# Top-k attention: the scaled row maxima move from VectorE to GpSimd, and ScalarE's copy of the turned weights moves ahead of the next exponentials

## The chip, the cores and the metric

One Trainium2 chip, one program on all 8 of its cores (two dies of four). A batch of 2 is split 4 cores to a batch element; each core works on its own, with no exchange. The metric is device time in microseconds of the slowest core. A profile is taken of one execution, on the slowest core of it.

## The reference

Four transformer layers of a diffusion model run one after the other on x (2 x 1024 x 256, fp32), with 16 heads of 16 channels: self-attention, cross-attention to a context of 154 rows, windowed attention, **top-k cross-attention**, another cross-attention, self-attention, cross-attention, with layer norms, modulations and MLPs between. The part that is changed is the top-k cross-attention of layer L1:

```
q = (h @ w_q + b_q).reshape(B, L, H, D)          # L = 1024, H = 16, D = 16
k, v from ctx @ w_kv + b_kv                       # 154 rows
scores = einsum('bqhd,bkhd->bhqk', q, k) / sqrt(D)
top_s, top_i = top_k(scores, 16)                  # of 154
attn = softmax(top_s)
o = einsum('bhqk,bhqkd->bqhd', attn, v gathered by top_i)
```

The kernel never gathers. It takes exp of all 154 scores less the row's maximum, and subtracts exp of the same row in which the 16 largest have been struck out (set to -3e38). What is left is the softmax numerator of the 16 largest alone, zero elsewhere; it is multiplied with all of v, and a column of ones beside v gives the row sums.

## The kernel before

The kernel goes through 8 token stages (projections, layer norms, MLPs) with an attention stage after each of the first 7. Engines have their programs written out by hand, each in a fixed order, with semaphores between them. The top-k stage is the fourth attention stage.

It has 8 halves p (4 groups of four heads, two halves of 512 queries), and each half has 8 tiles k, so 64 tiles n = 8p + k. A tile is 128 queries of two heads: 128 x 308 scores. Two tiles make one block of 128 queries with four heads, and tiles alternate between two sets of buffers. For each tile:

- **TensorE** `scores` (L1613): two products into PSUM bank PS_MAX + k % 2. It waits for the strikes and for the first exponentials of tile n - 2 (`max_done`, `all_exp_ready`).
- **VectorE** `strike` (L1952 to L1966): MAX8 gives the 8 largest of each head, MATCH_REPLACE8 strikes them, MAX8 and MATCH_REPLACE8 again give and strike the next 8. Each MATCH_REPLACE8 stands as two rows in a trace, a MATCH_VALUE_LOAD and the replacing itself. Between the two first strikes stands L1957, the small 128 x 2 product neg_top = -SCALE * maximum. A strike begins when the second exponentials of tile n - 2 are done (`weight_ready`).
- **ScalarE** `all_exponentials` (L1781, two instructions): exp of all scores with neg_top as the bias. `rest_exponentials` (L1790, two instructions): exp of the struck row.
- **GpSimd** L1285: the difference of the two, the weights. It also does the splitting of the stage's last query chunk into bf16 parts in tiles 4 to 9 (L639, L642, L645), and in the last tiles one piece each of gating weights and biases of the next token stage (L1213, L1218, L1225).
- **TensorE** `turn` (L1630, L1631): four transposes of the weights into PSUM.
- **ScalarE**, once for two tiles: `turned_copy` (L1799, 128 x 512) and `rest_copy` (L1807, 26 x 512) bring the turned weights of a block to SBUF.
- **TensorE** `pv` (L1643, L1646): 8 products with v and 8 with the rest of v.

ScalarE's order before is, for an even k: rest_copy of the block before last, rest_exponentials(k - 1), all_exponentials(k); for an odd k: rest_exponentials(k - 1), all_exponentials(k), turned_copy. The block that turned_copy takes at an odd k is that of tiles k - 3 and k - 2; it waits on `turn_full` for the turn of tile k - 2. In every half there are also `raw` (L1688, one copy), `final` (L1699, two copies), `turn_raw` (L1565, four transposes), `turn_norm` (L1573) and VectorE's `normalise` (L1846, L1848), which bring the output of an earlier half to its place.

TensorE's order in step k is: scores(k + 2), turn(k - 1), turn_raw at k = 5, pv at even k, turn_norm at k = 0. It is in order too, so turn(k - 1) stands behind scores(k + 2), which waits for all_exponentials(k).

Of the kernel before, what the change touches and what calls it, by code (L numbers as in the profile page):

```python
# [281 lines left out]
def build_program(nc, ins, out):  # L282
# [3 lines left out]
    with ctx:  # L286
        def sb(name, shape, dt=F32):
            return ctx.enter_context(nc.sbuf_tensor(name, shape, dt))
# [31 lines left out]
        branch_bias, branch_gate = sb("branch_bias", [P, 2, D]), sb("branch_gate", [P, 2, D])  # L320
        ones_row = sb("ones_row", [2, HG * SP], BF16)
        minus_half = sb("minus_half", [P, 4])

        WBYTES = (28 * 1024, 20 * 1024)
        weights = [sb(f"weights{i}", [P, WBYTES[i] // 4]) for i in range(2)]
# [17 lines left out]
        def bf(ap):  # L343
# [114 lines left out]
        top_ready, weight_ready, prob_ready, turn_full, turned = (  # L458
            sem(n) for n in ("top_ready", "weight_ready", "prob_ready", "turn_full", "turned"))
        turned_rest, all_exp_ready = sem("turned_rest"), sem("all_exp_ready")  # L460
        neg_top_ready = sem("neg_top_ready")
        max_link = sem("max_link")
        topk_link, topk_hold = sem("topk_link"), sem("topk_hold")
# [798 lines left out]
        def pool_attention(pool, s):  # L1262
            a = ATTENTION[s]
            if s == 0:
                pool_modulations(pool)
            pieces = gating_pieces(s + 1)
            if a[0] != "topk":
                if late_split(s):
                    for m in range(KT):
                        pool_split(pool, late_split(s), m)  # L1270
                for piece in pieces:
                    pool_gating(pool, s + 1, piece)
                return
            first_gating = halves(a) * 8 - 2 - len(pieces)
            for p in range(halves(a)):
                for k in range(8):
                    n = p * 8 + k
                    if 0 <= n - first_gating < len(pieces):
                        pool_gating(pool, s + 1, pieces[n - first_gating])
                    if TOPK_LATE_SPLIT <= n < TOPK_LATE_SPLIT + KT * PARTS:  # L1280
                        pool_split(pool, late_split(s), *divmod(n - TOPK_LATE_SPLIT, PARTS))
                    if n >= 2:
                        pool.wait_ge(turn_full, base(s, "topk") * 8 + n - 1)
                    pool.wait_ge(weight_ready, base(s, "topk") * 8 + n + 1)
                    nc.gpsimd.tensor_tensor(tk_prob(k % 2), tk_exp(k % 2), tk_rest[k % 2], ALU.subtract).then_inc(prob_ready, 1)  # L1285
# [482 lines left out]
        def act_topk(act, s, raw, final):  # L1768
            a = ATTENTION[s]
            tb = base(s, "topk")  # L1770
            HV = halves(a)

            def all_exponentials(p, k):
                n = p * 8 + k
                b2 = k % 2
                act.wait_ge(neg_top_ready, tb * 8 + n + 1)
                if n >= 2:
                    act.wait_ge(prob_ready, tb * 8 + n - 1)
                act.wait_ge(max_done, base(s, "max") + n + 1)
                for b in range(2):  # L1780
                    last = nc.scalar.activation(tk_exp(b2)[:, b, :], ps[:, PS_MAX + b2, b * S:(b + 1) * S], ACT.Exp,  # L1781
                                                bias=neg_top[b2][:, b:b + 1], scale=SCALE)
                last.then_inc(all_exp_ready, 1)

            def rest_exponentials(p, k):
                n = p * 8 + k
                b2 = k % 2
                act.wait_ge(top_ready, tb * 16 + 2 * n + 2)
                for b in range(2):
                    last = nc.scalar.activation(tk_rest[b2][:, b, :], tk_left(b2)[:, b, :], ACT.Exp,  # L1790
                                                bias=neg_top[b2][:, b:b + 1], scale=SCALE)
                last.then_inc(weight_ready, 1)

            def turned_copy(p, t):
                m = p * 4 + t
                act.wait_ge(turn_full, tb * 8 + 2 * (m + 1))
                if m >= 2:
                    act.wait_ge(pv_done, base(s, "pv") + m - 1)
                nc.scalar.activation(turned_main(t % 2), ps[:, PS_EXP + t % 2, :].rearrange("p (j t) -> p j t", j=HG), ACT.Copy)\  # L1799
                    .then_inc(turned, 1)  # L1800

            def rest_copy(p, t):
                m = p * 4 + t
                act.wait_ge(turn_full, tb * 8 + 2 * (m + 1))
                if m >= 2:
                    act.wait_ge(pv_done, base(s, "pv") + m - 1)
                nc.scalar.activation(turned_last(t % 2), ps[0:SR, PS_EXP + 2 + t % 2, :].rearrange("p (j t) -> p j t", j=HG), ACT.Copy)\  # L1807
                    .then_inc(turned_rest, 1)

            for p in range(HV):  # L1810
                for k in range(8):
                    if k % 2 == 0 and k >= 4:
                        rest_copy(p, k // 2 - 2)
                    elif k % 2 == 0 and p:
                        rest_copy(p - 1, k // 2 + 2)
                    if k:
                        rest_exponentials(p, k - 1)
                    elif p:
                        rest_exponentials(p - 1, 7)
                    all_exponentials(p, k)  # L1820
                    if k % 2 == 1 and k >= 3:
                        turned_copy(p, k // 2 - 1)
                    if k == 1 and p:
                        turned_copy(p - 1, 3)
                    if k == 4 and p:
                        raw(p - 1)
                    if k == 2 and p >= 2:
                        final(p - 2)
            rest_exponentials(HV - 1, 7)
            final(HV - 2)  # L1830
            rest_copy(HV - 1, 2)
            turned_copy(HV - 1, 3)
            rest_copy(HV - 1, 3)
            raw(HV - 1)
            final(HV - 1)
# [97 lines left out]
        def dve_topk(dve, s, normalise):  # L1933
            a = ATTENTION[s]
            mb, tb = base(s, "max"), base(s, "topk")

            def strike(p, k):
                n = p * 8 + k
                b2 = k % 2
                at = tb * 40 + n * 5  # L1940
                scores = [ps[:, PS_MAX + b2, b * S:(b + 1) * S] for b in range(2)]
                left = [tk_left(b2)[:, b, :] for b in range(2)]

                def hold(sem_, value):

                    dve.wait_ge(sem_, value)
                    dve.sem_inc(topk_hold, 1)

                if n >= 2:
                    hold(weight_ready, tb * 8 + n - 1)  # L1950
                hold(max_full, mb + n + 1)
                nc.vector.max(top1[b2][:, 0, :], scores[0]).then_inc(topk_link, 1)  # L1952
                nc.vector.max(top1[b2][:, 1, :], scores[1]).then_inc(top_ready, 1)
                hold(topk_link, at + 1)
                nc.vector.match_replace(left[0], top1[b2][:, 0, :], scores[0], BIG).then_inc(topk_link, 1)
                hold(top_ready, tb * 16 + 2 * n + 1)
                nc.vector.tensor_scalar(neg_top[b2], top1[b2][:, :, 0], -SCALE, None, ALU.mult).then_inc(neg_top_ready, 1)  # L1957
                nc.vector.match_replace(left[1], top1[b2][:, 1, :], scores[1], BIG).then_inc(max_done, 1)  # L1958
                hold(topk_link, at + 2)
                nc.vector.max(top2[b2][:, 0, :], left[0]).then_inc(topk_link, 1)  # L1960
                hold(max_done, mb + n + 1)
                nc.vector.max(top2[b2][:, 1, :], left[1]).then_inc(topk_link, 1)
                hold(topk_link, at + 3)
                nc.vector.match_replace(left[0], top2[b2][:, 0, :], left[0], BIG).then_inc(topk_link, 1)
                hold(topk_link, at + 4)
                nc.vector.match_replace(left[1], top2[b2][:, 1, :], left[1], BIG).then_inc(top_ready, 1)  # L1966

            for p in range(halves(a)):
                for k in range(8):
                    strike(p, k)  # L1970
                    if k == 7 and p:
                        normalise(p - 1)
            normalise(halves(a) - 1)
# [47 lines left out]
        def _(pool):  # L2021
            nc.gpsimd.memset(ones_row.bitcast(F32)[:, :], ONE_BF16_TWICE).then_inc(ones_row_ready, 1)
            nc.gpsimd.memset(ident[:, :], 0.0).then_inc(pool_link, 1)
            nc.gpsimd.memset(minus_half[:, :], -0.5).then_inc(pool_link, 1)
            pool.wait_ge(pool_link, 2)
            nc.gpsimd.affine_select(out=ident[:, :], in_=ident[:, :], compare_op=ALU.not_equal, fill=1.0, base=0,
                                    pattern=[[-1, P]], channel_multiplier=1).then_inc(pool_link, 1)
# [310 lines left out]
```

## Time and profile before

| what | value |
|---|---|
| times of three runs | 1053.27, 1054.10, 1111.24 us (median 1054.1) |
| the profiled execution's own time | 1047.18 us |
| its span on the slowest core (core 5) | 1045.0 us |
| spans of the other cores | 1033.8 to 1042.2 us |
| mean granted TensorE clock, core 5 | 0.868 of full speed |
| busy: PE, DVE, ACT, POOL | 84%, 62%, 51%, 25% of the span |
| top-k stage, first to last MAX8 of a tile | 542.6 to 688.8 us |

Busy shares are means over stages with different limits; the top-k stage is about a seventh of the span, and in it the order is another one than in the whole.

### The profile page before, as it was taken

The page shows a single profiled execution, that of the slowest core. Times are in us where ns is not written, and L with a number is a line of the kernel's source. Part 1 is how long each engine was busy: PE and PEld are TensorE (multiplying, and loading weights), DVE is VectorE, ACT ScalarE, POOL GpSimd, SP SyncE. Part 2 cuts the span into 40 slices and gives each one's busy share as a digit, 9 for nine tenths or more (in the row PEclk, how much of TensorE's full clock was granted, in tenths as well). Part 3 has the DMA queues.
Part 4 walks back from the last instruction along what each step waited for, and adds up shares of the span by engine and source line. Part 5 has one row for each costly group of instructions (what it writes and reads, how often), then busy time and mean ns, then how long its engine had stood idle before and what let it go on. Part 6 is the DMA issues. An engine that isn't in the chain of part 4 may idle for free.

```text
span 1045.0 us, 15803 instructions; the slowest of 8 cores (1033.8 to 1045.0 us)
## 1 busy us (share of the span) xinstructions
PE 882.4 (84%) x5152; PEld 442.1 (42%) x5152; DVE 651.9 (62%) x1916; ACT 531.8 (51%) x942; POOL 260.1 (25%) x324
## 2 busy tenths in 40 slices
PE   3889999999888889987778778789998898799577
PEld 1542222222242346655544444454646235333335
DVE  5987888888076541164479999954224665684231
ACT  2534666666834642153747888852113465257242
POOL 4513803500021430042025335633001121110021
PEclk9887999999997999995995656669999699789668
DMA  8556102000026300067033510000002310740110
GB/s 253 155 135 171 26 16 87 16 1 1 1 77 184 95 1 1 3 190 165 18 90 94 155 57 2 1 2 0 1 0 68 110 51 14 184 131 1 44 33 11
DMA packets 42232, 69.12 MB, mean 66 GB/s; under 512 B 10398, under 2 KB 30630, under 8 KB 41382
## 3 DMA queue, kind: packets, MB, share of 16 engines
q1 hardware_dynamic: 41530, 67.95, 23.6%
q8 instruction: 42, 0.69, 0.3%
q14 instruction: 40, 0.33, 0.1%
q10 hardware_dynamic: 620, 0.15, 0.1%
HBM read 51.54 MB, written 14.61 MB: 63 GB/s over the span
## 4 chain that ended last, share of the span: by engine, by line
PE 49%; DVE 25%; issue 10%; ACT 6%; DMA 4%; SPq 3%; POOL 2%; ACTq 0%; DVEq 0%; POOLq 0%
PE ps L754 9%; PE ps L730 8%; PE ps L1319 6%; DVE work L1873 6%; PE ps L1393 5%; DVE work L1876 3%; PE ps L1431 3%; PE ps L766 3%; PE ps L1354 2%; ACT work L1737 2%; DVE work L1952 2%; DVE work L1958 2%; PE ps L1324 2%; PE ps L1565 2%; SPq L1088 1%
## 5 line engine op out<-in xcount | busy, mean ns | idle before, releaser
L1737 ACT ACTIVATE work<-ps 128x1024 f32<-128x1024 f32 (+1 forms) x232 | 220.8, 983 | 156.1 <-PE ps L1354 55.9
L1873 DVE TENSOR_REDUCE work<-ps 128x1 f32<-128x512 f32 x320 | 206.9, 686 | 43.6 <-PE ps L1319 40.7
L1319 PE MATMUL ps<-work 96*128 96x512 bf16 x320 | 122.0, 417 | 12.1 <-DVE work L1873 7.8
L654 POOL TENSOR_TENSOR work<-work,minus_half 128x2 f32<-128x2 f32 (+1 forms) x36 | 27.2, 758 | 412.9 <-DVE work L879 412.9
L754 PE MATMUL ps<-work,weights 128*128 128x512 f32 (+1 forms) x224 | 93.2, 578 | 2.7 <-ACT work L795 2.7
L1876 DVE TENSOR_REDUCE work<-ps 128x2 f32<-128x308 f32 x144 | 62.5, 475 | 43.8 <-PE ps L1324 41.6
L905 DVE TENSOR_TENSOR x<-x,ps 128x512 f32<-128x512 f32 (+1 forms) x34 | 21.7, 638 | 96.9 <-PE ps L730 96.5
L1319 PEld LDWEIGHTS ps<-work 96*128 96x128 bf16 x320 | 28.5, 99 | 119.0 <-DVE work L1873 106.2
L1285 POOL TENSOR_TENSOR work<-work 128x308 f32<-128x308 f32 x64 | 53.6, 837 | 80.3 <-ACT work L1790 71.9
L766 PE MATMUL ps<-work,weights 128*128 128x512 f32 (+1 forms) x144 | 65.1, 604 | 9.6 <-ACT work L795 7.3
L1846 DVE RECIPROCAL work<-ps 128x16 f32<-128x16 f32 (+1 forms) x48 | 11.8, 245 | 98.3 <-PE ps L1565 98.3
L1354 PE MATMUL ps<-work 98*128 98x512 bf16 x256 | 70.3, 391 | 3.0 <-ACT work L1737 2.8
L1393 PE MATMUL ps<-work,v_ones 128*32 128x512 f32 x512 | 69.5, 614 | 0.4 <-ACT work L1737 0.4
L730 PE MATMUL ps<-weights,work 128*128 128x256 f32 x288 | 63.5, 381 | 2.5 <-ACTq L836 1.4
L754 PEld LDWEIGHTS ps<-work,weights 128*128 128x128 f32 x224 | 44.3, 199 | 49.1 <-issue 46.7
L645 POOL TENSOR_TENSOR work<-work 128x512 bf16<-128x512 f32 (+1 forms) x36 | 46.5, 1292 | 74.0 <-DVE work L867 74.0
L1324 PE MATMUL ps<-work 96*128 96x154 bf16 (+1 forms) x288 | 44.9, 268 | 18.0 <-DVE work L1876 5.6
L730 PEld LDWEIGHTS ps<-weights,work 128*128 128x128 f32 x288 | 54.3, 190 | 12.2 <-ACTq L836 2.8
L795 ACT ACTIVATE work<-ps,mod 128x512 f32<-128x512 f32 (+1 forms) x30 | 21.3, 762 | 74.9 <-PE ps L694 74.9
L1613 PE MATMUL ps<-work 96*128 96x154 bf16 x128 | 25.2, 296 | 34.0 <-ACT work L1781 33.8
L1781 ACT ACTIVATE work<-ps,work 128x154 f32<-128x154 f32 x128 | 42.6, 384 | 21.2 <-DVE work L1958 20.9
L1699 ACT ACTIVATE o_t<-ps,small 64x256 f32<-64x256 f32 (+1 forms) x96 | 43.2, 450 | 19.4 <-PE ps L1573 18.0
(142 smaller groups left out, 1567.1 us busy)
## 6 DMA issues: line engine op xcount, KB each, us to landing
q_parts<-work SPq DMA_DIRECT2D x20, 384.0 KB, 2.7
work<-q_parts SPq DMA_DIRECT2D x37, 192.0 KB, 3.4
work<-q_parts SPq DMA_DIRECT2D x37, 128.0 KB, 3.3
k_parts<-work SPq DMA_DIRECT2D x12, 384.0 KB, 3.1
work<-k_parts SPq DMA_DIRECT2D x24, 192.0 KB, 3.8
work<-k_parts SPq DMA_DIRECT2D x24, 128.0 KB, 3.6
work<-q_parts SPq DMA_DIRECT2D x37, 64.0 KB, 3.2
weights<-in_L_xcond_w_ada SPq DMA_DIRECT2D x1, 2304.0 KB, 11.8
```

Of the source, the lines that this page charges most:

```text
L645: nc.gpsimd.tensor_tensor(third, rest, second, ALU.subtract).then_inc(lo_ready, 1)
L730: last = nc.tensor.matmul(ps[:, n % 4, at * D:(at + 1) * D], src, w[:, k, :], start=(k == 0), stop=(k == ks - 1))
L754: last = nc.tensor.matmul(ps[:, n % 4, 0:W], w[:, k, mm * P:(mm + 1) * P], xt[it["xt"] % 2][:, k, 0:W], start=(k == 0), stop=(k == KT - 1))
L766: last = nc.tensor.matmul(ps[:, n % 4, 0:wq], w[:, k, col:col + P], xt[it["xt"] % 2][:, k, 0:wq], start=(k == 0), stop=(k == KT - 1))
L1285: nc.gpsimd.tensor_tensor(tk_prob(k % 2), tk_exp(k % 2), tk_rest[k % 2], ALU.subtract).then_inc(prob_ready, 1)
L1319: last = nc.tensor.matmul(dst, qs[0:R_PAIRS, j, t * P:(t + 1) * P], k_cols(a, u, R_PAIRS, j, kh * CW, CW), start=True, stop=True)
L1324: last = nc.tensor.matmul(dst[:, b * S:(b + 1) * S], qs[0:R_MAX, j, t * P:(t + 1) * P], k_cols(a, u, R_MAX, j, 0, S), start=True, stop=True)
L1354: last = nc.tensor.matmul(dst, k_cols(a, u, R_ALL, j, kt * P, P), qs[0:R_ALL, j, :], start=True, stop=True)
L1393: last = nc.tensor.matmul(out_bank[32 * j:32 * j + 32, :], v_ones[:, kt, u * HG + j, :], pr[:, j % 2 * CW:(j % 2 + 1) * CW], start=(kt == ...
L1737: nc.scalar.activation(dst, src, ACT.Exp, scale=SCALE).then_inc(exp_done, 1)
L1873: ins_ = nc.vector.tensor_reduce(rows_max[:, j, t, kh:kh + 1], src, AX.X, ALU.max)
L1876: ins_ = nc.vector.tensor_reduce(negs[:, jp * 2:jp * 2 + 2, t], src[:, 0:2 * S].rearrange("p (a s) -> p a s", a=2), AX.X, ALU.max, negate= ...
```

## The change

Three edits.

- VectorE no longer computes neg_top. GpSimd does, as a 128 x 2 product of the maxima with a constant tile `minus_scale`. It does so one tile ahead: in step n it first waits for the first maxima of tile n + 1 and scales them, then does its gating or splitting piece, then the weights of tile n.
- `minus_scale` is set by one memset at the kernel's start, with a semaphore of its own.
- ScalarE's turned_copy at odd k moves from behind all_exponentials(k) to ahead of it.

```diff
+        minus_scale = sb("minus_scale", [P, 2])
...
+        scale_set = sem("scale_set")
...
             first_gating = halves(a) * 8 - 2 - len(pieces)
+            def negative_top(n):
+                pool.wait_ge(top_ready, base(s, "topk") * 16 + 2 * n + 1)
+                nc.gpsimd.tensor_tensor(neg_top[n % 2], top1[n % 2][:, :, 0], minus_scale[:, :], ALU.mult).then_inc(neg_top_ready, 1)
+
+            pool.wait_ge(scale_set, 1)
+            negative_top(0)
             for p in range(halves(a)):
                 for k in range(8):
                     n = p * 8 + k
+                    if n + 1 < 8 * halves(a):
+                        negative_top(n + 1)
                     if 0 <= n - first_gating < len(pieces):
                         pool_gating(pool, s + 1, pieces[n - first_gating])
...
-                    all_exponentials(p, k)
                     if k % 2 == 1 and k >= 3:
                         turned_copy(p, k // 2 - 1)
                     if k == 1 and p:
                         turned_copy(p - 1, 3)
+                    all_exponentials(p, k)
...
                 hold(top_ready, tb * 16 + 2 * n + 1)
-                nc.vector.tensor_scalar(neg_top[b2], top1[b2][:, :, 0], -SCALE, None, ALU.mult).then_inc(neg_top_ready, 1)
                 nc.vector.match_replace(left[1], top1[b2][:, 1, :], scores[1], BIG).then_inc(max_done, 1)
...
             nc.gpsimd.memset(minus_half[:, :], -0.5).then_inc(pool_link, 1)
+            nc.gpsimd.memset(minus_scale[:, :], -SCALE).then_inc(scale_set, 1)
```

## Rows read from the trace of the kernel before

**Rows 1.** Windows view, top-k stage, core 5: PE, PEld, DVE, ACT, POOL busy; PE clock; DMA.

```profile
542.00:692.00 150.00, 114.65 (x903) 62.25 (x902) 146.62 (x846) 122.47 (x340) 71.85 (x89) 0.61 0.21 61
```

**Rows 2.** Waits in the top-k stage: us in total, times, longest.

```profile
PE ps L1613 <- ACT work L1781: 33.8, 34, 2.1
ACT work L1781 <- DVE work L1958: 20.9, 34, 1.4
```

**Rows 3.** Timeline of DVE, first tiles and last: start, length, engine, line.

```profile
542.60 0.33 DVE L1952 MAX8 work<-ps 128x8 f32<-128x154 f32 x1 [3.95 <-PE ps L1613]
...
543.37 0.16 DVE L1957 TENSOR_SCALAR work<-work 128x2 f32<-128x2 f32 x1
543.44 0.08 DVE L1958 MATCH_VALUE_LOAD work<-work,ps 128x8 f32 x1
...
544.78 0.32 DVE L1952 MAX8 work<-ps 128x8 f32<-128x154 f32 x1
...
688.79 0.32 DVE L1952 MAX8 work<-ps 128x8 f32<-128x154 f32 x1
```

**Rows 4.** One line's view, DVE L1957: shortest, median and longest in ns.

```profile
L1957 DVE TENSOR_SCALAR work<-work x64: 156/159/819, 543.4 to 689.6; 128x2 f32<-128x2 f32 x64
```

**Rows 5.** Groups by line: DVE L1957's busy us and mean ns, then idle before.

```profile
L1957 DVE TENSOR_SCALAR work<-work 128x2 f32<-128x2 f32 x64 | 13.0, 204 | 0.8 <-issue 0.4
```

**Rows 6.** Timeline: DVE L1957 beside GpSimd's L1285.

```profile
600.41 0.84 POOL L1285 TENSOR_TENSOR work<-work 128x308 f32<-128x308 f32 x1 [1.43 <-PE ps L1631]
600.49 0.78 DVE L1957 TENSOR_SCALAR work<-work 128x2 f32<-128x2 f32 x1
```

**Rows 7.** Timeline of DVE: a normalise and the next tile's first MAX8.

```profile
578.40 0.25 DVE L1846 RECIPROCAL work<-ps 128x16 f32<-128x16 f32 x1
...
579.02 0.32 DVE L1952 MAX8 work<-ps 128x8 f32<-128x154 f32 x1
```

**Rows 8.** Timeline: ACT, POOL and PE through two tiles.

```profile
605.51 0.74 ACT L1790 ACTIVATE work<-work 128x154 f32<-128x154 f32 x2
...
606.27 0.67 ACT L1781 ACTIVATE work<-ps,work 128x154 f32<-128x154 f32 x2
...
606.39 0.83 POOL L1285 TENSOR_TENSOR work<-work 128x308 f32<-128x308 f32 x1 [1.50 <-ACT work L1790]
...
606.83 0.60 ACT L1799 ACTIVATE work<-ps 128x512 f32<-128x512 f32 x1
...
607.30 0.57 ACT L1807 ACTIVATE work<-ps 26x512 f32<-26x512 f32 x1
...
607.78 0.72 ACT L1790 ACTIVATE work<-work 128x154 f32<-128x154 f32 x2
...
608.64 0.83 POOL L1285 TENSOR_TENSOR work<-work 128x308 f32<-128x308 f32 x1 [1.42 <-ACT work L1790]
...
610.23 0.42 PE L1631 MATMUL ps<-ident,work 128*26 128x128 f32 x1
```

**Rows 9.** Timeline, end of the stage: a shorter turn, and PE to ACT.

```profile
689.79 0.83 POOL L1285 TENSOR_TENSOR work<-work 128x308 f32<-128x308 f32 x1 [0.80 <-PE ps L1631]
...
691.06 0.27 PE L1631 MATMUL ps<-ident,work 128*26 128x128 f32 x1
...
693.83 0.64 PE L1573 MATMUL ps<-ident,work 128*128 128x128 f32 x2
694.50 0.95 ACT L1699 ACTIVATE o_t<-ps,small 64x256 f32<-64x256 f32 x2 [2.60 <-PE ps L1573]
```

**Rows 10.** Timeline of PE: turn_raw ahead of the next scores.

```profile
593.65 1.06 PE L1565 MATMUL ps<-ident,work 128*128 128x128 f32 x4
594.51 0.46 PE L1613 MATMUL ps<-work 96*128 96x154 bf16 x2
```

**Rows 11.** One line's view: GpSimd's smallest product.

```profile
L1249 POOL TENSOR_TENSOR mod<-weights,small x5: 199/203/208, 109.3 to 190.4; 128x6 f32<-128x6 f32 x2, 128x10 f32<-128x10 f32 x1, 128x8 f32<-128x8 f32 x1, 128x4 f32<-128x4 f32 x1
```

**Rows 12.** Timeline of GpSimd: one splitting piece.

```profile
553.61 1.16 POOL L639 TENSOR_TENSOR work<-work 128x512 f32<-128x512 f32 x1
```

## The prediction

> **What bounds it now.** I read the busy times of the top-k stage first, since every edit but one memset lies in it. VectorE is busy for 146.6 of 150 us there, ScalarE 122.5, TensorE 114.7, GpSimd 71.9 [rows 1]. The waits say the same: ScalarE waits for VectorE's strike (20.9 us) and TensorE for ScalarE's exponentials (33.8 us) [rows 2], but VectorE waits for nobody worth a row. Then the timeline gives the pace. A tile begins 2.18 us after the one before when nothing is in the way, 2.17 in most others; the first MAX8 of tile 0 is at 542.60 and that of tile 63 at 688.79 [rows 3], so the mean is 146.19 / 63 = 2.32 us a tile, 4.64 for a pair of tiles. Of the 9.5 us above 63 x 2.17, six normalises are 6 x 0.62 = 3.7 us (578.40 to 579.02 [rows 7]), and L1957 when it is held up is 2.9 us (below); 2.9 us are short pauses of VectorE.
>
> **Edit 1, L1957 leaves VectorE.** Two terms. In the free case the next instruction starts 0.07 us after L1957 does (543.37 to 543.44 [rows 3]), since such instructions overlap: 64 x 0.07 = 4.5 us. And L1957 has a median of 159 ns and a maximum of 819 [rows 4]; its 64 executions are busy for 13.0 us in all [rows 5], so 13.0 - 64 x 0.159 = 2.9 us are hold-ups. One is seen: L1957 starts at 600.49 and ends at 601.27 while GpSimd's L1285 runs from 600.41 to 601.25 [rows 6]. It ends when the other engine ends. If VectorE stayed the bound, the edit would give 4.5 + 2.9 = 7.4 us, and the pair would take 4.64 - 2 x 7.4 / 64 = 4.41 us.
>
> The Trainium skill ("SBUF — State Buffer", Who interferes with whom) says that a tensor_scalar of VectorE can take the port pair that it shares with GpSimd, and that whoever comes second is held for the whole instruction. By that rule the trace's 0.78 us is explained, and MAX8 and MATCH_REPLACE8, which have one input each, stay free of it.
>
> **The product on GpSimd.** It isn't in the trace. The smallest product there takes 0.20 us [rows 11], the large one 0.83 [rows 8]; I take 0.20, as 128 x 2 is near to 128 x 6. It can't be below zero: the maxima have to be there first. They are there at about T + 0.54 of a tile begun at T (second MAX8, 0.23 after the first, 0.31 long). With 0.14 us of handing on (ScalarE's end at 606.25 to GpSimd's start at 606.39 [rows 8]) neg_top is ready at T + 0.9 to T + 1.5. all_exponentials also needs L1958, which ends at T + 1.15 after the edit. So at 0.20 it costs nothing, at 0.83 0.4 us of a tile's exponentials, for which the scores of two tiles later wait, and those have 1.8 us in hand. Cover: L1958. Cost taken: nothing.
>
> GpSimd's program is in order, so the gating or splitting piece of step n and the weights of tile n now stand behind the maxima of tile n + 1. A splitting piece (1.16 us [rows 12]) can then push the weights back: VectorE at its own pace has tile n + 1's neg_top done at T(n+1) + 0.9, the piece ends at + 2.05, and the weights could have begun at + 1.0. That is up to 1 us, for six pieces, but turn(n) stands behind scores(n + 2) on TensorE, which waits for exponentials that begin at T(n+1) + 1.24 or later; about half remains, once or twice. I take 0.3 us. The memset (one small one among the constants) hides behind the first loads: nothing.
>
> **Edit 2, turned_copy ahead of all_exponentials.** No instruction is added, and ScalarE isn't full. But it adds a wait. At odd k, turned_copy needs turn(k - 2), and all_exponentials(k) is now queued behind that wait, then rest_copy and rest_exponentials(k). This closes a ring over two tiles, from rest_exponentials of one odd tile to that of the next. From [rows 8, 9]:
> - rest_exponentials start to GpSimd's start, 605.51 to 606.39: 0.88
> - the weights on GpSimd: 0.83
> - their end (608.64 + 0.83 = 609.47) to the turn's end (610.23 + 0.42 = 610.65): 1.18
> - TensorE's end to ScalarE's start (693.83 + 0.64 = 694.47 to 694.50): 0.03
> - turned_copy, start to next start (606.83 to 607.30): 0.47
> - all_exponentials (606.27 to 606.83): 0.56
> - rest_copy (607.30 to 607.78): 0.48
>
> The sum is 4.43 us for a pair. Without the moved call the 0.56 isn't in it: 3.87, well under 4.64, so the ring doesn't bind now. After the change it equals what VectorE alone would take (4.41). The other exponentials and raw or final lie inside the time in which ScalarE waits for the turn: after rest_exponentials of an odd tile come 0.76 (605.51 to 606.27) + 0.56 + 0.95 (final [rows 9]) + 0.72 = 2.99 us of ScalarE's own, in one pair of four, against 0.88 + 0.83 + 1.18 = 2.89 until the turn is done.
>
> One more thing is late in the ring once per half. turn_raw holds TensorE for 0.86 us (593.65 to 594.51 [rows 10]) ahead of scores(k + 2), behind which the odd turn stands. Counting from the ring's start, scores would end their wait at about +1.5 (the even tile's exponentials end at 0.76 + 0.67) and turn_raw ends at about +1.96, so the turn begins 0.4 us late, 7 x 0.4 = 2.9 us.
>
> **The sum.** Before, 32 x 4.64 = 148.5 us. After, 32 x 4.43 + 2.9 = 144.7. VectorE's normalises are absorbed by the two sets of buffers, but two limits that are equal don't hide each other's pauses wholly; for that and the splitting pieces I take 0.8 us. That is 145.5, 3 us less. The stage's end sets the next stage's start, so the gain goes through: span 1045.0 - 3 = 1042.0, own time 1047.2 - 3 = 1044.2. The two nearer runs shown (1053.3 and 1054.1) are 0.6% above the profiled execution; against the median of 1054.1 the forecast is **1051 us**.
>
> **Rivals.**
> - *VectorE stays the bound.* The whole 7.4 us are won: 1046.7. The ring must then stay under 4.41. For it: at the faster clock a turn is done 691.33 - 690.62 = 0.71 us after the weights instead of 1.18 [rows 9], and the ring is 3.96. Against it: the granted clock is 0.61 over the stage [rows 1]; between 0.5 (1.2 GHz) and 1.0 (2.4 GHz) that is the lower level for 78% of the time. The Trainium skill ("TensorE: Matmul & The Clock Gate", Part 1) says that throttled is the default and activity releases it; here TensorE is busy for 76% and still mostly at the lower level, so a little more activity from a shorter stage is weak ground for this rival. Chance 0.22.
> - *The ring is longer than the old pace*, slower than before. Place: ScalarE's wait for turn(k - 2), with the exponentials and then VectorE's strike (through `weight_ready`) queued behind it. It decides at 4.64 us a pair less turn_raw's 0.09, so 0.12 us above my sum. Three handings-on are in it, and the one from TensorE to ScalarE has a modelled end. At 0.3 us more a pair the stage takes 32 x 4.73 + 2.9 = 154.3, +5.8 us: 1060. For it: ScalarE never waited for a turn before, so no row shows this wait. Against it: all seven terms are start-to-start rows. Chance 0.23.
> - *Nothing moves*: ring and turn_raw together come to within 1 us of 4.64 a pair, 1054. The stall only changes engines. Chance 0.13.
> - *My forecast*, 1 to 5 us won, 1049 to 1053: 0.42.
>
> **How the numbers follow.** From 1046.7 less some 2.5 for the spread between executions (the profiled one is 7 us under the median) to 1060: **1044 to 1060**. Two per cent is 21 us, about what a measurement of this kernel can tell from no change; a stage of 148.5 us would have to change by a seventh. No case does: same 0.95. Slower 0.03 (a ring above 5.2 us a pair, if two further queued pieces came into it), faster 0.02.
>
> **What would show it.** VectorE: tile starts of 2.10 us in the free case, no L1957, no rows stretched beside L1285. GpSimd: a 128 x 2 product of 0.2 us at T + 0.7, 64 times. ScalarE: L1799 with a new idle time released by L1631, near 0.9 us, at most of the 32 pairs; L1781 at odd tiles released by nothing. VectorE: L1952 released by L1790, a wait that doesn't exist now; if it is there, the ring binds, and its pair time must be near 4.5. If L1952 waits for nothing and the mean tile is 2.2 us, the first rival holds; if the pair is over 4.64 with L1799 waiting long, the second. What would make me wrong: the odd turn being done before ScalarE gets there, for instance at another clock, or a product on GpSimd near 1 us.

## The result, and the profile after

The changed kernel takes 1049.8 us (median of 8 runs, 1048.0 the lowest), the kernel before 1057.2 by the same count and 1054.1 by the runs shown earlier. The ratio of undisturbed runs is **0.9951, interval 0.9933 to 0.9970**: some 5 us faster. A second measurement on another occasion gives 0.9959 (0.9942 to 0.9975). Both medians over all runs hold a few in which the cores of one die ran at a lower clock, so the ratio leaves these out. The forecast was 3 us, from 1054 to 1051, in a range of 1044 to 1060.

First the windows view of the top-k stage on core 5 of the changed kernel, columns as in [rows 1].

```profile
542.00:692.00 150.00, 123.60 (x943) 66.57 (x942) 139.53 (x782) 123.33 (x346) 84.10 (x154) 0.59 0.20 61
```

The stage now ends inside this window, so VectorE's 139.5 us are all that it has to do. GpSimd has 154 instructions instead of 89.

Then VectorE's timeline, which answers to [rows 3]: the first two tiles and the last.

```profile
542.53 0.33 DVE L1962 MAX8 work<-ps 128x8 f32<-128x154 f32 x1 [3.95 <-PE ps L1623]
...
543.08 0.31 DVE L1965 MATCH_REPLACE8 work<-work,ps 128x154 f32<-128x154 f32 x1
543.30 0.08 DVE L1967 MATCH_VALUE_LOAD work<-work,ps 128x8 f32 x1
...
544.64 0.32 DVE L1962 MAX8 work<-ps 128x8 f32<-128x154 f32 x1
...
681.50 0.33 DVE L1962 MAX8 work<-ps 128x8 f32<-128x154 f32 x1
```

L1967 follows L1965 by 0.22 us, with nothing between them. A tile takes 2.10 us where nothing is in its way (2.11 between these first two), and from the first to the last tile it is 681.50 - 542.53 = 139.0 us, against 146.2. This span of 63 tiles is **the stage** in all that follows; the eight cores of a run agree on it within 0.4 us in these two kernels, so it shows smaller differences than the total can.

The waits of the same stage, columns as in [rows 2]:

```profile
POOL work L1279 <- DVE work L1963: 32.6, 44, 3.4
...
PE ps L1623 <- ACT work L1791: 23.2, 48, 2.1
ACT work L1809 <- PE ps L1641: 18.0, 24, 1.2
...
ACT work L1791 <- DVE work L1967: 1.7, 4, 0.6
```

Two things have changed places. ScalarE's exponentials (now L1791) no longer wait for the strike, 1.7 us instead of 20.9; and turned_copy (now L1809) waits for the turn, 18.0 us in 24 of the 32 pairs. The wait that the prediction named is there, but in no row does VectorE's first MAX8 wait for ScalarE.

GpSimd's product, and, on ScalarE's timeline, the ring of the prediction: the closed path from the rest_exponentials of one odd tile (604.76) through GpSimd's weights, TensorE's turn and turned_copy to the rest_exponentials of the next odd tile (609.18).

```profile
L1279 POOL TENSOR_TENSOR work<-work,minus_scale x64: 187/190/196, 543.2 to 682.2; 128x2 f32<-128x2 f32 x64
```

```profile
604.76 0.72 ACT L1800 ACTIVATE work<-work 128x154 f32<-128x154 f32 x2
605.39 0.64 ACT L1791 ACTIVATE work<-ps,work 128x154 f32<-128x154 f32 x2
605.93 0.57 ACT L1698 ACTIVATE work<-ps 128x512 f32<-128x512 f32 x1
606.41 0.72 ACT L1800 ACTIVATE work<-work 128x154 f32<-128x154 f32 x2
607.67 0.60 ACT L1809 ACTIVATE work<-ps 128x512 f32<-128x512 f32 x1 [0.53 <-PE ps L1641]
608.16 0.67 ACT L1791 ACTIVATE work<-ps,work 128x154 f32<-128x154 f32 x2
608.71 0.57 ACT L1817 ACTIVATE work<-ps 26x512 f32<-26x512 f32 x1
609.18 0.72 ACT L1800 ACTIVATE work<-work 128x154 f32<-128x154 f32 x2
```

The product is 0.19 us. The ring takes 4.42 us: turned_copy (L1809) has waited 0.53 us for the turn in it, and the exponentials (L1791) stand behind it.

### The profile page after: what moved, and what is told of

The parts are those of the page before. It is cut to its first block, busy times and chain, and to the rows that moved or that the text cites. A ratio compares the mean times of both kernels' runs of the same rounds, so it can differ in the third digit from the quotient of the medians.

```text
span 1049.3 us, 15805 instructions; the slowest of 8 cores (1032.9 to 1049.3 us)
## 1 busy us (share of the span) xinstructions
PE 904.9 (86%) x5152; PEld 452.0 (43%) x5152; DVE 640.0 (61%) x1852; ACT 530.3 (51%) x942; POOL 269.7 (26%) x389
## 4 chain that ended last, share of the span: by engine, by line
PE 53%; DVE 21%; issue 10%; ACT 7%; DMA 4%; SPq 3%; POOL 2%; ACTq 1%; DVEq 0%; POOLq 0%
PE ps L756 9%; PE ps L732 9%; PE ps L1329 6%; DVE work L1883 6%; PE ps L1403 5%; PE ps L768 5%; DVE work L1886 3%; PE ps L1441 3%; PE ps L1364 2%; ACT work L1747 2%; DVE work L1962 2%; PE ps L1575 2%; SPq L1090 2%; PE ps L1412 1%; PE ps L1334 1%
## 5 line engine op out<-in xcount | busy, mean ns | idle before, releaser
L756 PE MATMUL ps<-work,weights 128*128 128x512 f32 (+1 forms) x224 | 99.3, 608 | 2.7 <-ACT work L797 2.7
L768 PE MATMUL ps<-work,weights 128*128 128x512 f32 (+1 forms) x144 | 69.2, 634 | 9.6 <-ACT work L797 7.3
L756 PEld LDWEIGHTS ps<-work,weights 128*128 128x128 f32 x224 | 46.5, 209 | 53.0 <-issue 50.6
L732 PE MATMUL ps<-weights,work 128*128 128x256 f32 x288 | 66.2, 392 | 2.5 <-ACTq L838 1.4
L1640 PE MATMUL ps<-ident,work 128*128 128x128 f32 x128 | 50.8, 402 | 1.7 <-POOL work L1295 1.6
L1641 PE MATMUL ps<-ident,work 128*26 128x128 f32 x128 | 49.6, 393 | 0.0
```

What stands on the lines that cost most here:

```text
L732: last = nc.tensor.matmul(ps[:, n % 4, at * D:(at + 1) * D], src, w[:, k, :], start=(k == 0), stop=(k == ks - 1))
L756: last = nc.tensor.matmul(ps[:, n % 4, 0:W], w[:, k, mm * P:(mm + 1) * P], xt[it["xt"] % 2][:, k, 0:W], start=(k == 0), stop=(k == KT - 1))
L768: last = nc.tensor.matmul(ps[:, n % 4, 0:wq], w[:, k, col:col + P], xt[it["xt"] % 2][:, k, 0:wq], start=(k == 0), stop=(k == KT - 1))
L1640: nc.tensor.transpose(ps[:, PS_EXP + t % 2, j * P:(j + 1) * P], pr[:, 0:P], ident[:, :])
```

## The experiments

The stage in each kernel, mean of its eight cores, and the ratio of the whole kernel to the one before:

| kernel | stage, us | last MAX8 of a tile to the stage's last raw copy, us | ratio, interval |
|---|---|---|---|
| before | 146.2 | 9.2 to 9.9 | 1 |
| the change, two measurements | 138.9, 138.8 | 9.8 to 10.5 | 0.9951 (0.9933 to 0.9970), 0.9959 (0.9942 to 0.9975) |
| edit 1 alone, two measurements | 138.4, 138.3 | 8.5 to 9.8 | 0.9946 (0.9925 to 0.9968), 0.9948 (0.9923 to 0.9973) |
| edit 2 alone | 147.2 | 9.1 to 9.9 | 1.0040 (1.0013 to 1.0066) |
| product on both engines | 146.7 | 9.2 to 9.9 | 1.0024 (0.9993 to 1.0055) |
| spare copy in the ring | 154.6 | 10.3 to 11.0 | 1.0089 (1.0062 to 1.0117) |
| spare copy in the shadow | 141.9 | 9.8 to 10.5 | 0.9988 (0.9963 to 1.0012) |
| turn_raw twice | 144.1 | 10.6 | 1.0002 (0.9971 to 1.0033) |
| last strike left out, new order | 137.6 | 9.8 to 10.5 | 0.9921 (0.9892 to 0.9950) |
| last strike left out, old order | 128.2 | 8.6 to 9.5 | 0.9825 (0.9768 to 0.9882) |

**The change again**, on the chip of the next three.

> The changed kernel once more, beside the kernel before on the same chip. First to last MAX8 of the top-k stage (63 intervals) was 146.2 us before and 139.0 in the first profile of the change. Both theories expect 139 us again and 5 to 7 us less in all; if the total gains only some 5, the rest of the 7.2 is lost outside the stage, and the granted clock outside it should be lower than that of before; with the same clock the total should gain 7.

Stage 138.8. From the last tile's first MAX8 to the end it takes 356.9 us (mean of the cores) against 354.8 before; in the first profile of the change it was 359.4, at a mean clock of 0.856 on one die, against 0.869 before. The second profile has a clock of 0.869 and 0.868 on the two dies, 0.871 and 0.869 before. So the lower clock belongs to that one execution, and of what the stage wins 2.1 us are lost behind it. What comes ahead of the stage can't be set against this: the first MAX8 comes at 538.5 us before and at 541.6 and 541.7 with the change (means of the cores), but in the other kernels, whose programs there are the changed kernel's or those of before, it comes anywhere from 538.8 to 541.6.

**Edit 1 alone, edit 2 alone.**

```diff
+                    all_exponentials(p, k)
                     if k % 2 == 1 and k >= 3:
                         turned_copy(p, k // 2 - 1)
                     if k == 1 and p:
                         turned_copy(p - 1, 3)
-                    all_exponentials(p, k)
```

This is edit 1 alone, against the changed kernel. Edit 2 alone is the same move the other way round, made in the kernel before.

> Edit 1 alone (product on GpSimd, ScalarE's order as before). Theory A, VectorE is the bound and edit 1 is the whole gain: 139 us first to last MAX8, total as with the whole change within 1 us. Theory B, the ring through ScalarE (turned_copy ahead of the exponentials) takes part of the gain: 1 to 4 us faster than the whole change, stage 136 to 138. Theory C, the order is needed for the gain (ScalarE too late without it): stage 142 or more.

138.4 us, and 138.3 in the later measurement, between theory A's 139 and theory B's 136 to 138. Edit 1 is the whole gain, and the order takes a little of it: 0.5 us in the stage and 1.0 at its end. The last raw copy is 9.2 us behind the last tile's first MAX8 in the mean, 10.2 with both edits. 0.6 of this is there already when the last tile's rest_exponentials start: 2.9 us behind that MAX8 instead of 2.3, since ScalarE has fallen behind in the ring. Edit 2 alone, where VectorE is slower, has 2.3 and an end like that of before.

> Edit 2 alone (VectorE still makes neg_top, turned_copy ahead of all_exponentials). Theory A: the ring takes 4.43 us a pair, VectorE 4.64, so nothing: stage 146 us, total as before within 1 us, ScalarE waits some 15 us for the turns. Theory B: the ring and VectorE's pauses don't hide each other: stage 147 to 149, 1 to 3 us slower than before.

147.2 us, one more than before. That is theory B's number, but not its cause: the pair takes 4.67 us, not 4.43, and no row has VectorE waiting for ScalarE. The groups by line of VectorE's small product in this kernel say what it is, beside [rows 5]:

```profile
L1957 DVE TENSOR_SCALAR work<-work 128x2 f32<-128x2 f32 x64 | 14.1, 220 | 0.8 <-issue 0.2
```

It is held up by 14.1 - 64 x 0.159 = 3.9 us instead of 2.9: with ScalarE's times moved, GpSimd's big subtraction falls on L1957 five times instead of three, on every core; its gating and splitting pieces fall on it five times in both. The total is 4 us slower by the ratio (1.4 to 6.9); the stage explains 1 of that, and the other 3 stay open.

**Product on both engines.** The change, with VectorE's small product put back, into a tile that nobody reads.

```diff
+                nc.vector.tensor_scalar(spare_top[:, :], top1[b2][:, :, 0], -SCALE, None, ALU.mult)
                 nc.vector.match_replace(left[1], top1[b2][:, 1, :], scores[1], BIG).then_inc(max_done, 1)
```

> The changed kernel, with VectorE making the same small product too, into a spare tile that nobody reads. Theory A, VectorE is the bound at 2.10 us a tile: the 4.5 us of the free case come back and some of the 2.9 us of hold-ups by GpSimd, which now has 64 more instructions: stage 144 to 147 us. Theory B, the ring is the bound: 0.07 us a tile has room under it, stage 139 to 141.

146.7, as theory A has it: an instruction of 0.16 us on VectorE, needed by no one, costs 7.9 us in 64 tiles. It is 4.5 of issue and, in the mean of the cores, 3.4 of hold-ups (its 64 are busy for 13.3 to 13.8 us). So in the changed kernel too a longer VectorE program shows in full.

**A spare copy, in the ring and out of it.** One ScalarE copy of 0.5 us more for each pair, into a spare tile (its shape is left out here):

```diff
 # in the ring
+                    if k % 2 == 1:
+                        nc.scalar.activation(spare, v_ctx[:, 0, :, :], ACT.Copy)
                     all_exponentials(p, k)
 # in the shadow
                     all_exponentials(p, k)
+                    if k % 2 == 0:
+                        nc.scalar.activation(spare, v_ctx[:, 0, :, :], ACT.Copy)
```

> The changed kernel, with one spare ScalarE copy (128 x 512, SBUF to SBUF, into a tile nobody reads, some 0.5 us) at every odd k, between turned_copy and all_exponentials. Theory A, a ring of 4.43 us a pair stands just beside VectorE's 4.41: the ring becomes 4.9, the bound, and the stage (first to last MAX8, 138.8 us with the change) grows by 32 x 0.5 less what slack there is: 150 to 156 us. Theory B, no ring of that length, ScalarE only has to be less than full: its load goes from 4.2 to 4.7 us a pair, stage 146 to 149.

> The same spare copy, but at even k behind all_exponentials, in the time in which ScalarE otherwise waits for the turn. Theory A, the ring: the copy takes the place of waiting, in half of the pairs (without raw or final); stage 139 to 145 us, at least 8 us under the kernel with the copy in the ring. Theory B, load only: the same as the copy in the ring within 2 us.

154.6 and 141.9, both as theory A has it: the same instruction in the same number, 12.7 us apart by its place alone. Inside the ring it costs 15.8 / 32 = 0.49 us each, its whole length: as soon as the ring is longer, it is the bound, so there was next to no slack. Its timeline:

```profile
603.80 0.72 ACT L1801 ACTIVATE work<-work 128x154 f32<-128x154 f32 x2
...
606.25 0.60 ACT L1810 ACTIVATE work<-ps 128x512 f32<-128x512 f32 x1 [0.55 <-PE ps L1642]
606.74 0.62 ACT L1836 ACTIVATE spare<-v_ctx 128x512 f32<-128x512 f32 x1
607.26 0.66 ACT L1792 ACTIVATE work<-ps,work 128x154 f32<-128x154 f32 x2
```

The copy (L1836) pushes the exponentials back by 0.5 us. And VectorE's first MAX8 of a tile now has a wait that neither kernel had, for ScalarE's rest_exponentials:

```profile
DVE work L1965 <- ACT work L1801: 10.6, 19, 0.6
```

**turn_raw twice.**

```diff
-            for t in range(a[3] // P):
+            for r in range(2 if a[0] == "topk" else 1):
+                for t in range(a[3] // P):
... (the transpose below moves in with them)
```

> The changed kernel with the four transposes of turn_raw in the top-k stage done twice (0.86 us more of TensorE a half, same result). The prediction held turn_raw to be in the ring at 0.4 us a half, 2.9 us in all. Theory A, it is: with twice the time each half loses up to 0.86 more, stage 142 to 145 us (138.8 with the change). Theory B, VectorE's two sets of buffers take it: stage under 140.

144.1, as theory A has it. 5.3 / 7 = 0.76 of the 0.86 us added shows in each half. VectorE's timeline in it, at the second tile of a pair:

```profile
623.85 0.33 DVE L1963 MAX8 work<-ps 128x8 f32<-128x154 f32 x1
...
628.26 0.33 DVE L1963 MAX8 work<-ps 128x8 f32<-128x154 f32 x1
...
632.69 0.33 DVE L1963 MAX8 work<-ps 128x8 f32<-128x154 f32 x1
```

They are 4.41 and 4.43 us apart, where VectorE alone takes 4.20: this is the ring's pace, seen on VectorE. The rows show no idle time: a wait of 0.2 us disappears under the instruction ahead, which is 0.30 us long while the next one starts 0.22 us after it when nothing holds it.

**The last strike left out.** To see the floor under VectorE, each tile loses its last MATCH_REPLACE8 (the second head of a pair keeps its places 9 to 16 in the rest, so the output is another). In the first two kernels VectorE waits for its own last instruction and then raises the signal:

```diff
-                hold(topk_link, at + 4)
-                nc.vector.match_replace(left[1], top2[b2][:, 1, :], left[1], BIG).then_inc(top_ready, 1)
+                hold(topk_link, at + 5)
+                dve.sem_inc(top_ready, 1)
```

> The changed kernel, with VectorE's last strike of each tile left out (the second head of a pair keeps its places 9 to 16, so its output is another). VectorE's free tile goes from 2.10 to about 1.85 us. Theory A, the ring of 4.4 us a pair is the floor of this order: stage 136 to 139 us, hardly less than the 138.8 of the change. Theory B, VectorE alone is the bound: 31.5 x 3.7 + 6 = 123 us.

> The same strike left out, product on GpSimd, ScalarE's order as before. Theory A: the ring is 3.9 us, so ScalarE's own load of 4.2 us a pair is the floor: stage 130 to 135 us, 4 to 8 us under the short strike in the new order. Theory B: the two orders are the same within 1 us.

Neither theory's number came: 154.9 us in both orders, ratios 1.0069 (1.0049 to 1.0090) and 1.0093 (1.0066 to 1.0119), with less work than before. The timeline shows the mistake in the experiment:

```profile
601.87 0.30 DVE L1973 MATCH_REPLACE8 work<-work 128x154 f32<-128x154 f32 x1
602.64 0.33 DVE L1962 MAX8 work<-ps 128x8 f32<-128x154 f32 x1 [0.46 <-DVE work L1973]
```

An instruction that waits for the one just ahead of it starts 0.77 us behind it instead of 0.22. VectorE became slower by this than the strike had cost, and hid both floors. With the signal on the instruction itself:

```diff
-                nc.vector.match_replace(left[0], ...).then_inc(topk_link, 1)
-                hold(topk_link, at + 4)
-                nc.vector.match_replace(left[1], ...).then_inc(top_ready, 1)
+                nc.vector.match_replace(left[0], ...).then_inc(top_ready, 1)
```

> The changed kernel without VectorE's last strike of each tile (output differs: the second head of a pair keeps its places 9 to 16), this time with the signal that the strikes are done on the instruction ahead of it, so that VectorE doesn't wait for itself. VectorE's free tile is then 2.10 - 0.29 = 1.81 us. Theory A, the ring is the floor of this order at 4.4 us a pair: stage 134 to 139 us, at most 5 us under the change. Theory B, VectorE alone: 63 x 1.81 + 6 = 120 us.

> The same strike left out with ScalarE's order as before. Theory A: no ring of 4.4, the floor is ScalarE's own load of 4.2 us a pair: 130 to 134 us, 3 to 7 us under the new order. Theory B: as the new order within 1 us.

137.6 and 128.2 (this edit also counts four signals to a tile instead of five). In the new order 18 us less of VectorE's work win 1.2, as theory A has it; in the old order 10.1, more than theory A's 130 to 134 allows. The idle time ahead of the first MAX8 in the new order, and then in the old:

```profile
L1962 DVE MAX8 work<-ps x64: 315/325/327, 543.2 to 680.7; 128x8 f32<-128x154 f32 x64
its engine sat idle before it (us, times) until:
  ACT work L1800: 13.6, 30
```

```profile
L1962 DVE MAX8 work<-ps x64: 315/325/327, 544.6 to 672.8; 128x8 f32<-128x154 f32 x64
its engine sat idle before it (us, times) until:
  PE ps L1623: 4.0, 1
  ACT work L1800: 3.8, 12
```

So the ring is the floor of the new order, 137.6 / 31.5 = 4.37 us a pair. The old order runs at 128.2 / 31.5 = 4.07, and its floor isn't the ScalarE load of 4.2 that I had taken for it, but its own, shorter ring. Here are ScalarE and the turn in it:

```profile
553.01 0.72 ACT L1800 ACTIVATE work<-work 128x154 f32<-128x154 f32 x2
...
555.46 0.42 PE L1641 MATMUL ps<-ident,work 128*26 128x128 f32 x1
...
555.92 0.60 ACT L1809 ACTIVATE work<-ps 128x512 f32<-128x512 f32 x1
556.41 0.57 ACT L1817 ACTIVATE work<-ps 26x512 f32<-26x512 f32 x1
556.89 0.72 ACT L1800 ACTIVATE work<-work 128x154 f32<-128x154 f32 x2
```

turned_copy starts when the turn ends (555.88), and the pair takes 556.89 - 553.01 = 3.88 us. On each core 8 to 10 of the 31 pairs take 3.87 or 3.88 in the old order, and 15 or 16 take 4.42 in the new one; the rest are longer by turn_raw or final, or shorter by a faster turn.

**Edit 1 alone, again.**

> Edit 1 alone once more: stage 138.3 us and last copy of the stage some 9.3 us behind the last tile's first MAX8 (138.8 and 10.2 with both edits). If both hold again, the order is 1.4 us dearer than the old one, and edit 1 alone is the better kernel of the two, ratio to before 0.993 to 0.996.

Both hold. It is the better version by stage and tail (1.5 us less than the whole change); by the ratios, 0.9946 and 0.9948 against 0.9951 and 0.9959, the intervals overlap and the total doesn't settle it.

## Why the prediction was right, and which term was not

- *Edit 1 is worth 7.4 us where VectorE is the bound*: shown. 7.9 in the stage with edit 1 alone, 7.9 back with the product on both engines. Of the two terms 4.5 and 2.9, the second depends on where GpSimd's work falls: 2.9, 3.9 and 3.4 us in three kernels.
- *GpSimd's product costs nothing*: 0.19 us (0.20 taken), and the exponentials behind it wait 1.7 us in the whole stage. With edit 1 alone the stage is at VectorE's pace. The 0.3 us for pieces in front of the weights was not measured by itself.
- *A ring of 4.43 us a pair closes through ScalarE, and is VectorE's equal*: shown, 4.42 on the timeline, and a copy put in it costs its whole length. That the old order's ring is 3.87 is seen too, in the kernel without the last strike.
- **The sum of the stage is where it missed.** Mine was 32 x 4.43 + 2.9 (turn_raw) + 0.8 = 145.5 for 64 tiles. Measured are 138.8 x 64 / 63 = 141.0. The ring with turn_raw in it was mis-sized. In the new order without the last strike its 31 pairs take 136.5 us (mean of the cores), where my terms give 31 x 4.43 + 2.9 = 140.2. Two terms make this up. turn_raw was taken at 0.4 us in each half; a pair with it takes 4.57 instead of 4.42, so it is 0.15, and 1.9 us too much in seven halves. And every turn was priced at the lower clock, 1.18 us behind the weights, though the granted clock of 0.61 [rows 1] put a fifth of the stage at the upper level; 3 to 7 of a core's 32 turns were shorter, which saves 2.4 us in all. Smaller pieces, such as final's 0.12, go the other way. A last part of the 4.5 us isn't in the ring: it is the 0.6 us by which ScalarE has fallen behind at the last tile, and it is paid behind the stage.
- So the ring takes 4.40 us a pair, as much as VectorE with its normalises in the kernel with edit 1 alone (136.3 / 31), and costs 0.5 us of edit 1's gain in the stage, where I let it take 4.4. By the prediction's own signs, a mean tile of 2.2 us and no wait of the first MAX8 (L1952, now L1962) for ScalarE, the rival "VectorE stays the bound" is the one that happened in the stage.
- *The gain goes through to the end*: not wholly, and this is what brought the total back near the forecast. 7.4 us are won in the stage; the ratio says 4 to 5. In the second profile of the change the next stage's first product comes 10.1 us behind the last tile's first MAX8 instead of 9.6 (the end of the ring, which I had left out); 0.5 us more are lost up to the next attention stage and 1.1 in the rest of the kernel. The loss returns in other kernels: from the last tile's first MAX8 to the end the six profiles with edit 1 and the new order take 356.0 to 359.4 us, the eight others 354.6 to 355.6. For the part behind the ring's end I found no cause, and it stays open.

So the sign, the range and both mechanisms were right. The nearness of the total was partly luck: two errors of opposite sign partly met. The stage gained 4.5 us more than my sum gave it, and 2 us were lost behind it that my sum didn't have.

## What to carry to other kernels

Before moving a call ahead of another on an in-order engine, add up the closed path over all engines that the new order makes, from the call to the same call one buffer turn later; if it comes to the bound engine's pace, nothing is won by the move and every pause shows. What an instruction costs on the bound engine is its issue and its hold-ups, not its length: 0.12 us here, for one of 0.16, of which 0.07 is issue. A probe that makes an engine faster should carry its signal on an instruction, not on a wait for the engine's own result.

## What the hardware showed that I had not expected

- The small tensor_scalar of VectorE is held up until a GpSimd instruction ends, in every kernel that has it, not by the subtraction alone but by gating and splitting pieces too (three and five of the eight hold-ups before, on every core), and how often depends on the phase between engines: 2.9 to 3.9 us for 64. MAX8 is not held (312 to 327 ns in all 64). This agrees with the Trainium skill ("SBUF — State Buffer", Who interferes with whom), by which a tensor_scalar can take the ports that it shares with GpSimd, and one-input instructions otherwise don't. What I hadn't expected is that reordering calls on ScalarE, a third engine, moves this by 1 us.
- A VectorE instruction that waits for its predecessor's result starts 0.77 us behind it, 0.55 later than one that doesn't wait (0.22).
- In the old order without the last strike the stage ran at a granted clock of 0.71 on core 3 (windows view, 542 to 670 us), in the new one at 0.60 (542 to 675), so between two orders of the same calls the clock differs. Part of the 9.4 us between these two floors is therefore the shorter turns of the upper level (2.4 GHz) and not the order itself. The turns shorter than the usual 1.17 us save 5.7 us in the old order and 2.4 in the new (means of the cores), so about 3 of the 9.4 us, an estimate that takes each saving to show whole. The order itself is seen with turns at the lower level (1.2 GHz): 3.87 us a pair against 4.42. The two rows:

```profile
542.00:670.00 128.00, 101.87 (x860) 56.93 (x859) 118.40 (x628) 116.51 (x327) 78.23 (x147) 0.71 0.27 77
```

```profile
542.00:675.00 133.00, 111.43 (x847) 60.22 (x845) 116.74 (x618) 111.37 (x318) 76.41 (x144) 0.60 0.23 70
```
